# The last 20 experts' first tiles put at the end and scattered by addition into three accumulators

**Profile.** How to read it: one execution, slowest core, us unless ns; L and a number is a source line. 1 busy time by engine, 2 the same in 40 slices (tenths; PEclk the granted TensorE clock), 3 DMA queues, 4 the chain that set the end, 5 groups by cost and what they waited for, 6 DMA issues and landing times.

```text
span 544.4 us, 10312 instructions
## 1 busy us (share of the span) xinstructions
PE 477.7 (88%) x2735; PEld 387.3 (71%) x2735; DVE 354.8 (65%) x1166; ACT 332.3 (61%) x1020; POOL 241.4 (44%) x255
## 2 busy tenths in 40 slices
PE   0887999999989799999998556999999999999865
PEld 0366768887768677878875435899998999989621
DVE  4859688387397489479679455566666656666432
ACT  4358776878667779777987622455555555555400
POOL 1336202001011562101568667676667766665710
PEclk9989999999989999999999868999999999999999
DMA  7930893000030210200286234999999999994398
GB/s 277 422 110 20 279 335 93 1 1 1 2 78 1 79 69 13 77 2 0 80 284 250 88 100 140 323 402 398 398 397 386 395 397 398 396 374 169 124 356 260
DMA packets 71128, 108.54 MB, mean 199 GB/s; under 512 B 10186, under 2 KB 49303, under 8 KB 70560
## 3 DMA queue, kind: packets, MB, share of 16 engines
q1 hardware_dynamic: 61904, 90.93, 47.4%
q0 software_dynamic: 9168, 16.95, 8.5%
HBM read 81.31 MB, written 34.77 MB: 213 GB/s over the span
## 4 chain that ended last, share of the span: by engine, by line
PE 57%; DVE 16%; ACT 9%; DMA 6%; issue 5%; POOL 4%; SPq 2%; POOLq 0%; DVEq 0%; ACTq 0%
PE ps L1358 14%; PE ps L1378 9%; PE ps L1131 9%; PE ps L1253 6%; DVE lg L882 3%; ACT lg L616 3%; PE ps L1127 2%; PE ps L1129 2%; PE ps L1128 2%; PE ps L1176 2%; ACT lg L559 2%; POOL slot_rows L467 2%; SPq L409 2%; PE ps L1234 2%; DMA pairs<-pair_rows 2%
## 5 line engine op out<-in xcount | busy, mean ns | idle before, releaser
L545 POOL DMA_INDIRECT pair_rows<-eout,dest x127 | 125.8, 990 | 56.9 <-DVE dest L1102 45.9
L1358 PE MATMUL ps<-wts,xg 128*128 128x192 f32 x508 | 105.2, 330 | 0.0
L1358 PEld LDWEIGHTS ps<-wts,xg 128*128 128x128 f32 x508 | 81.0, 193 | 0.1
L744 ACT ACTIVATE sact<-ps 128x96 f32<-128x96 f32 x127 | 31.8, 251 | 78.1 <-PE ps L1358 77.6
L1378 PE MATMUL ps<-wts,aT 96*128 96x256 f32 x254 | 76.0, 381 | 0.0
L1099 DVE COPY xg<-ps 128x256 f32<-128x256 f32 x127 | 53.9, 425 | 30.9 <-PE ps L1131 30.4
L616 ACT ACTIVATE lg<-lg,mneg 128x128 f32<-128x128 f32 (+1 forms) x128 | 56.4, 443 | 24.5 <-DVE mneg L882 24.4
L1112 DVE SCALAR_TENSOR_TENSOR aact<-sact,xrow,ps 128x96 f32<-128x96 f32 x127 | 39.9, 314 | 47.3 <-ACT sact L744 47.0
L467 POOL DMA_INDIRECT slot_rows<-rows,pair_slot x48 | 48.0, 1000 | 34.7 <-DVE hit L947 22.0
L1131 PE MATMUL ps<-ident,xrow 128*128 128x128 f32 x254 | 50.1, 278 | 11.6 <-DMA xrow<-slot_rows 11.6
L1253 PE MATMUL ps<-oT,wo_sb 128*128 128x256 f32 x256 | 58.3, 381 | 1.4 <-ACT oT L559 1.4
(11 more groups left out here) (195 smaller groups left out, 1040.6 us busy)
## 6 DMA issues: line engine op xcount, KB each, us to landing
wts<-in_experts_dram SPq DMA_DIRECT2D x127, 320.0 KB, 9.3
xrow<-slot_rows SPq DMA_DIRECT2D x127, 130.0 KB, 8.7
slot_rows<-zero SPq DMA_DIRECT2D x1, 8320.0 KB, 28.1
pairs<-pair_rows SPq DMA_DIRECT2D x16, 512.0 KB, 8.0
wT<-in_wq_t_dram SPq DMA_DIRECT2D x1, 2048.0 KB, 9.0
wq_raw<-in_wq_l_dram SPq DMA_DIRECT2D x1, 2048.0 KB, 16.6
wo_sb<-in_wo_l_dram SPq DMA_DIRECT2D x1, 2048.0 KB, 12.7
bm<-bias_rows SPq DMA_DIRECT2D x4, 512.0 KB, 3.5
```

The lines of the kernel that those rows point to most:

```text
L545: nc.gpsimd.indirect_dma_start(out=pair_d, out_offset=bass.IndirectOffsetOnAxis(ap=dest[:, t:t + 1], axis=0), in_=eout[t % NOUT][:], in_of ...
L1358: ins = nc.tensor.matmul(ps[:, 2 + u % 2, 0:I2], xg[u % 3][:, cc, :], wts[u % NBUF][:, cc * I2:(cc + 1) * I2], start=(cc == 0), stop=(cc = ...
```

**Old kernel.**

| what | before |
|---|---|
| median of 3 runs (lowest, highest) | 544.68 us (542.70, 546.98) |
| the profiled execution: its time, its span | 546.25 us, 544.4 us |
| PE, DVE, ACT, POOL busy | 477.7, 354.8, 332.3, 241.4 us |
| queue of plain DMAs; queue of indirect DMAs | 90.93 MB; 16.95 MB |
| zero fill of `slot_rows`: size, issued at, issue to landing | 8320 KB, 56.0 us, 28.1 us |
| second batch's mask loads issued; third batch's | 86.3 to 87.7 us; 149.2 to 151.0 us |
| DMA share busy, 100 to 130 us | 0.00 |
| row sends to `slot_rows`, issue to landing, median (300 to 350 us) | 2.5 us |
| scatters to `pair_rows`: count, time of one issue, first and last | 127, 0.98 us, 336.9 and 518.3 us |
| reads of the picks: count, size, landing (least, median, most) | 16, 512 KB, 2.2, 4.7, 8.9 us |

**Task.**

```python
probs = softmax(x2_gated @ gate_weight.T)
routing_weights, selected = top_k(probs, 8)          # normalised; 1024 tokens, 8192 picks
for e in range(64):                                   # 256 -> 2 x 96 -> 256
    gate, up = split(h @ wgu[e])
    final += combine[:, e][:, None] * ((silu(gate) * up) @ wd[e])
out = x2 + final
```

**Patch.** The first tiles of the last 20 experts, not 8, are placed at the end. The last 20 tiles no longer write their rows to `pair_rows` but are added, by scatters that accumulate in memory, into three `acc_rows` of 1 MB, each scatter behind the third before it. For that each row carries the token's number in a further column. As `pair_rows` is no longer written whole, it and the three accumulators are zeroed early. The eight picks are read while the last 20 tiles are worked, one pick for every two tiles; the three accumulators are read at the end. The adding is split 5 token blocks for DVE and 3 for PE, not 4 and 4, and both take 11 terms, not 8.

```diff
-        HELD = NE - TOPK
+        LATE, NACC = 20, 3
+        HELD, SETTLED = NE - LATE, TILES - LATE
+        SLOWER, DB = 2, 5
+        filled = 1 + 16 * (2 + NACC)
         SEQ = list(range(HELD)) + list(range(NE, TILES)) + list(range(HELD, NE))
...
+                if b == 1:
+                    for d in [pair_d] + acc_d:
+                        rows_of = d.rearrange("(a p) c -> p a c", p=P)
+                        sp.dma_start(rows_of, zero[:, 0:C].unsqueeze(1).to_broadcast(rows_of.shape)).then_inc(zeroed, 16)
...
+            for i in range(NOUT):
+                sp.wait_ge(scattered[i], 16 * len(range(i, SETTLED, NOUT)))
+            parts = (slice(0, DB), slice(DB, NTB))
+            by_block = lambda d: d.rearrange("(b p) c -> p b c", p=P)
             for r in range(TOPK):
-                last = TILES - TOPK + r
-                for i in range(NOUT) if r == 0 else [last % NOUT]:
-                    sp.wait_ge(scattered[i], 16 * len(range(i, last + 1, NOUT)))
-                k = TOPK - 1 - r
+                sp.wait_ge(out_copied, SETTLED + SLOWER * (r + 1))
                 for h in range(2):
...
+                    sp.dma_start(pairs[r][:, parts[h]], by_block(pair_d[r * NT:(r + 1) * NT])[:, parts[h]]).then_inc(wts_ld[2 * r + h], 16)
+            sp.wait_ge(dn_done, TILES)
+            for i in range(NACC):
+                last = max(t for t in range(SETTLED, TILES) if (t - SETTLED) % NACC == i)
+                for t in range(last, SETTLED - 1, -NACC):
+                    sp.wait_ge(scattered[t % NOUT], 16 * (t // NOUT + 1))
+                for h in range(2):
+                    sp.dma_start(accs[i][:, parts[h]], by_block(acc_d[i])[:, parts[h]]).then_inc(rows_ld[2 * i + h], 16)
...
-                    pool.wait_ge(zeroed, 17)
+                    pool.wait_ge(zeroed, filled)
...
-                nc.gpsimd.indirect_dma_start(
-                    out=pair_d, out_offset=bass.IndirectOffsetOnAxis(ap=dest[:, t:t + 1], axis=0),
-                    in_=eout[t % NOUT][:], in_offset=None, bounds_check=NPAIR - 1, oob_is_err=False).then_inc(scattered[t % NOUT], 16)
+                off = bass.IndirectOffsetOnAxis(ap=dest[:, t:t + 1], axis=0)
+                if t < SETTLED:
+                    nc.gpsimd.indirect_dma_start(out=pair_d, out_offset=off, in_=eout[t % NOUT][:], in_offset=None,
+                                                 bounds_check=NPAIR - 1, oob_is_err=False).then_inc(scattered[t % NOUT], 16)
+                else:
+                    if t - NACC >= SETTLED:
+                        pool.wait_ge(scattered[(t - NACC) % NOUT], 16 * ((t - NACC) // NOUT + 1))
+                    nc.gpsimd.indirect_dma_start(out=acc_d[(t - SETTLED) % NACC], out_offset=off, in_=eout[t % NOUT][:], in_offset=None,
+                                                 bounds_check=NT - 1, oob_is_err=False,
+                                                 compute_op=ALU.add).then_inc(scattered[t % NOUT], 16)
...
             for r in range(TOPK):
                 dve.wait_ge(wts_ld[2 * r], pair_landing(r, 0))
-                ins = V.tensor_tensor(x2tm[:, 0:HB], x2tm[:, 0:HB], pairs[r][:, 0:HB], ALU.add)
-                if r + 1 < TOPK:
+                link(V.tensor_tensor(x2tm[:, 0:DB], x2tm[:, 0:DB], pairs[r][:, 0:DB], ALU.add))
+            for i in range(NACC):
+                dve.wait_ge(rows_ld[2 * i], acc_landing(i, 0))
+                ins = V.tensor_tensor(x2tm[:, 0:DB], x2tm[:, 0:DB], accs[i][:, 0:DB], ALU.add)
+                if i + 1 < NACC:
                     link(ins)
```

More of the change, by code:

```diff
@@ L59, in adaln_attn_ffn @@
     slot_d = nc.dram_tensor("slot_rows", [NE * CAP, RW], F32, kind="Internal").ap()
+    acc_d = [nc.dram_tensor(f"acc_rows{i}", [NT, C], F32, kind="Internal").ap() for i in range(3)]
     pair_d = nc.dram_tensor("pair_rows", [NPAIR, C], F32, kind="Internal").ap()
@@ L212, in adaln_attn_ffn @@
         assert r1 + 5 * 8 * KIB <= 206 * KIB
+        accs = [at(f"accs{i}", [P, NTB, C], proj_base + 8 * KIB * i) for i in range(3)]
+        assert 3 * 8 * KIB <= NBUF * EW * 4
         pairs = [at(f"pairs{r}", [P, NTB, C], 8 * KIB * r if r < 3 else r1 + 8 * KIB * (r - 3)) for r in range(TOPK)]
@@ L317, in adaln_attn_ffn @@
         pair_landing = lambda r, h: 16 * (len(range(2 * r + h, TILES, NBUF)) + 1)
+        acc_landing = lambda i, h: 16 * (len(range(2 * i + h, TILES, NBUF)) + 1)
         COLS_AT = 8
-        HELD = NE - TOPK
+        LATE, NACC = 20, 3
+        HELD, SETTLED = NE - LATE, TILES - LATE
+        SLOWER, DB = 2, 5
+        filled = 1 + 16 * (2 + NACC)
         SEQ = list(range(HELD)) + list(range(NE, TILES)) + list(range(HELD, NE))
+        pe_blocks = [slice(i, min(i + 2, NTB)) for i in range(DB, NTB, 2)]
         block = ctx.enter_context(nc.Block())
@@ L402, in _ @@
                     load_rows(s, bass.ds(r, P))
+            for i in range(NOUT):
+                sp.wait_ge(scattered[i], 16 * len(range(i, SETTLED, NOUT)))
+            parts = (slice(0, DB), slice(DB, NTB))
+            by_block = lambda d: d.rearrange("(b p) c -> p b c", p=P)
             for r in range(TOPK):
-                last = TILES - TOPK + r
-                for i in range(NOUT) if r == 0 else [last % NOUT]:
-                    sp.wait_ge(scattered[i], 16 * len(range(i, last + 1, NOUT)))
-                k = TOPK - 1 - r
+                sp.wait_ge(out_copied, SETTLED + SLOWER * (r + 1))
                 for h in range(2):
-                    sp.dma_start(pairs[r][:, h * HB:(h + 1) * HB],
-                                 pair_d[k * NT + h * HB * P:k * NT + (h + 1) * HB * P].rearrange("(b p) c -> p b c", p=P)
-                                 ).then_inc(wts_ld[2 * r + h], 16)
+                    sp.dma_start(pairs[r][:, parts[h]], by_block(pair_d[r * NT:(r + 1) * NT])[:, parts[h]]).then_inc(wts_ld[2 * r + h], 16)
[6 more added lines that the diff above has]
+                    sp.dma_start(accs[i][:, parts[h]], by_block(acc_d[i])[:, parts[h]]).then_inc(rows_ld[2 * i + h], 16)
             out_t = out.rearrange("b (j p) c -> p (b j) c", p=P)
             sp.wait_ge(y_ready, 1)
-            sp.dma_start(out_t[:, 0:HB], x2tm[:, 0:HB]).then_inc(stored, 16)
-            for i in range(2):
+            sp.dma_start(out_t[:, 0:DB], x2tm[:, 0:DB]).then_inc(stored, 16)
+            for i, blocks in enumerate(pe_blocks):
                 sp.wait_ge(y_copied, i + 1)
-                sp.dma_start(out_t[:, HB + 2 * i:HB + 2 * i + 2], pairs[0][:, HB + 2 * i:HB + 2 * i + 2]).then_inc(stored, 16)
+                sp.dma_start(out_t[:, blocks], pairs[0][:, blocks]).then_inc(stored, 16)
             sp.wait_ge(stored, 48)
@@ L452, in masks, with number @@
                                             pattern=[[0, KV], [-1, P]], channel_multiplier=1).then_inc(bm_ready, 1)
+            def number(t, r):
+                nc.gpsimd.iota(r[:, :, C + 2], pattern=[[0, TOPK]], base=t * P, channel_multiplier=1,
+                               allow_small_or_imprecise_dtypes=True)
+                return nc.gpsimd.iota(r[:, :, C + 1], pattern=[[NT, TOPK]], base=t * P, channel_multiplier=1,
+                                      allow_small_or_imprecise_dtypes=True)
             def number_rows(t):
@@ L457, in number_rows @@
                     pool.wait_ge(sent[t % 2], sent_ahead(t))
-                nc.gpsimd.iota(r[:, :, C + 1], pattern=[[NT, TOPK]], base=t * P, channel_multiplier=1,
-                               allow_small_or_imprecise_dtypes=True).then_inc(ids_set, 1)
+                number(t, r).then_inc(ids_set, 1)
                 pool.wait_ge(ids_set, t + 1)
@@ L528, in _ @@
                 pool.wait_ge(sent[t % 2], sent_ahead(t))
-                nc.gpsimd.iota(rows[t % 2][:, :, C + 1], pattern=[[NT, TOPK]], base=t * P, channel_multiplier=1,
-                               allow_small_or_imprecise_dtypes=True).then_inc(ids_set, 1)
+                number(t, rows[t % 2]).then_inc(ids_set, 1)
             pool.wait_ge(ids_set, NTB)
@@ L754, in _ @@
                     copy(eout[d % NOUT][:], ps[:, 6 + d % 2, 0:C]).then_inc(out_copied, 1)
-            for i in range(2):
+            for i, blocks in enumerate(pe_blocks):
+                n = blocks.stop - blocks.start
                 act.wait_ge(pe_folded, i + 1)
-                copy(pairs[0][:, HB + 2 * i:HB + 2 * i + 2], ps[:, i, :].rearrange("p (b c) -> p b c", b=2)).then_inc(y_copied, 1)
+                copy(pairs[0][:, blocks], ps[:, i, 0:n * C].rearrange("p (b c) -> p b c", b=n)).then_inc(y_copied, 1)
         @block.vector
@@ L1091, in tile_table @@
                     V.tensor_scalar(to_dump[:, NE:TILES], valid[:, NE:TILES], 1.0, dump_p[:, 0:1], ALU.is_lt, ALU.mult).then_inc(cols_read, 1)
+            id_col = lambda s: C + 1 if s < SETTLED else C + 2
             for s in range(TILES + 1):
@@ L1101, in _ @@
                         dve.wait_ge(cols_read, 2)
```

(16 more changed lines are left out.)

**Estimate beforehand.** It took DMA behind the expert tiles to set the end: last scatter issued by 519.3, landed 521.8, accumulators read by 532.8, then 5.2 us gave 538; 1 us for slowed scatters made 539 us, range 533 to 556.

**Effect.** Change in run time: +2.7%.

The change made the kernel slower: 560.4 us in the median of 10 runs (555.78 to 562.72) against 545.15 us (542.70 to 546.98), a ratio of 1.0267 with a 95% interval of 1.0232 to 1.0301. The profiled execution after took 558.89 us, with a span of 557.1 us.

The account below looks back on a forecast made before the run.

Parts of the forecast that it names:

- the last landing: After the last scatter's issue by 519.3 us: landed about 2.5 us later, the row sends' median, at 521.8.
- The accumulating scatters keep nearly the experts' pace: Last twenty tiles: 1.0 us issue and 3.4 us average landing, waiting on the third before, cost 1 us over seven rounds.
- The path to the other side: Last twenty scatters: landings of 7.28 us, seven rounds of 8.3 us, 562 us in all; slower by over 1% had 0.30.
- The moved reads and the shorter end: 8 MB of pick reads move beside the tiles; behind the last scatter, three accumulators take 2 + 9 us, the end 5.2 us.
- The zero fill costs nothing: After 88 us, where queues are empty: some 11 MB of extra zero fill, about 40 us, counted as nothing.
- The pace of the moved reads: Pick reads beside the last tiles: paced over two tiles each, 2.8 us for 1 MB, while DMA stands half idle.

**Why the prediction was wrong.**

The forecast was 539 us, in a range of 533 to 556; the time was 560.4 us. The forecast was a sum of four steps. One of them failed, and the last landing was sized too small by 1.3 us.

**The accumulating scatters keep nearly the experts' pace: this step failed.** It took 1.0 us for the issue of each and 3.4 us for its landing, of which the wait on the third before would make a delay of 1 us over the last twenty tiles (0.2 us in each of seven rounds is 1.4 us). Measured, the last scatter started 19.2 us later than before (537.53 against 518.30 us). Both numbers of the step were too small. The issue took 1.56 us, and with 0.30 us between two that is 1.86 us a scatter against 1.41 us a tile, so the scatters fall behind without any wait. The landing took 7.1 us while the picks were read and 3.1 to 3.7 us on the chain of waits after that, so a round of three took 8 us against 4.2 us of tiles. How the step put the two together was off as well: a landing is counted from the start of its issue, so the 1.0 us was in it already, and what comes on top is 0.8 us from a landing to the next start (landed at 513.40, next start at 514.23 us).

**The slower time has two causes of about equal size. One is the wait of each accumulating scatter on the third before it, with landings lengthened to 7.1 us by the very reads that the change puts beside them. The other is what accumulating itself costs, above all 1.56 us for an issue in place of 0.98 us.**

| kernel | last 20 scatters, start to start | from the first of them to the end of the span | median time |
|---|---|---|---|
| before | 28.4 us | 54.5 us | 545.2 us |
| changed | 47.7 us | 67.3 us | 560.4 us |
| changed, with eight accumulators, of which three are read | 38.5 us | 58.6 us | 550.5 us |
| changed, with plain scatters into three buffers | 41.4 us | 59.1 us | 548.4 us |
| changed, with plain scatters into eight buffers, of which three are read | 28.3 us | 50.6 us | 541.3 us |
| changed, with the reads behind the scatters | 37.5 us | 81.4 us | 570.8 us |

When the last four of these were timed, the kernel before took 544.2 to 544.4 us. With eight accumulators, eight scatters can be under way and the wait on the third before is gone; all 20 issues then followed each other with 0.30 us between, so the dearer issue alone sets the 38.5 us. With plain scatters the addition is gone. From the first of the last twenty to the end, the wait accounts for 8.7 us when it is taken away first and 8.5 us when second, accumulating for 8.2 and 8.0 us. The medians give 9.9 or 7.1 us to the wait and 12.0 or 9.2 us to accumulating. But the profiled executions of both kernels with plain scatters began the last twenty at 487.5 and 487.7 us, the others at 489.8 to 490.4 us, and had this lead before 180 us, long before the scatters in question; some 2 us of the medians' differences may therefore not belong to accumulating. With both causes gone the scatters take as long as before the change.

That the reads lengthen the landings is shown with and without the addition. Accumulating, a landing on the chain of waits took 7.1 us beside the reads, 3.1 to 3.7 us after them, and 3.0 to 3.7 us where the reads came behind the scatters; plain, 5.9 to 6.3 us beside them and 2.1 to 2.4 us after. And without the reads the same wait on the third before costs nothing from the fifth scatter on: they started every 1.86 us. The Trainium skill, "DMA: Bandwidth & Descriptors", section "Queues, rings and completion order", states that each DMA engine goes round-robin between the queues that have work for it, and changes only at the end of a packet. The runs agree as far as they go: the scatters were slowed and not starved, for eight in flight went on every 1.86 us beside the same reads. How the added 3 to 4 us divide between the waiting for a turn and a memory that answers later was not measured.

**The path to the other side** was named with 562 us: landings as at the loaded end before, 7.28 us, in seven rounds of 8.3 us. The landing and the round were nearly right, 7.1 and 8 us, though the round was made up of the landing and 1.0 us of issue, and is the landing and 0.8 us to the next start. Not all rounds were of that kind: the first 12 scatters took 32.5 us (489.79 to 522.24), and the other 8 went at the pace of their issue, so that the last one landed at 541.3 and not at 546 us. That 562 us is so near the measured time is in part luck: the 3 us between the profiled span and the median made up for most of that difference, and the dearer issue, which sets the pace of the last 8, had not been counted. The fault was to give the 7.28 us, the one landing of a scatter beside reads that the chain of waits showed, the smaller chance, and to put the median of 2.5 us of sends without such reads into the sum. The 2.5 us were too small for the last landing too: it took 3.8 us.

**The moved reads and the shorter end: this step held.** Behind the last landing the forecast had 11 us for the three accumulators and 5.2 us to the end. The last scatter into the first accumulator, started at 535.67, landed at 539.34 us and let the first read go at 539.40; the last scatter, started at 537.53, landed at 541.3 us, and the next read went at 541.32. SyncE, DVE and PE after:

```profile
539.40 5.92 SPq L429 DMA_DIRECT2D accs<-acc_rows  x6
...
550.70 1.49 DVE L1151 TENSOR_TENSOR x2tm<-x2tm,accs 128x1280 f32<-128x1280 f32 x1 [1.27 <-DMA accs<-acc_rows]
...
551.65 0.50 PEld L1417 LDWEIGHTS ps<-accs,ident 128*128 128x128 f32 x2 [0.56 <-DMA accs<-acc_rows]
```

The last accumulator half is there at 551.65 us, 10.3 us after the last landing, and the end comes 5.4 us later, at 557.1. The chain of waits gives the last stretch to PE as one piece of 6.91 us, but the row of the weight loads shows PE waiting for the reads in it up to 551.65 us, so it is the reads that set it.

**The zero fill costs nothing: this held.** The 11 MB were issued from 89.7 us and filled the empty stretch, where the DMA share of 100 to 130 us went from 0.00 to 0.90, and the first of the last twenty scatters starts at the same time as before within 0.2 us.

**The pace of the moved reads** was about as forecast: 8 MB issued in 25.5 us (493.83 to 519.31), against 2.8 us a pick or 22.4 us in all. They were done long before the accumulators: DVE had added the last of them by 529.9 us and then idled 15.3 us. The stretch of 490 to 504 us that they were to fill was not evenly half idle, though. Its 0.49 was a mean: the DMA engines were 0.99 busy at 492 to 496 us, 0.17 at 496 to 500 and 0.02 at 500 to 504. And the landings of 2.2, 4.7 and 8.9 us in the table for the reads of the picks take in the output stores from the same tile; the view of the reads alone has 7.2, 8.0 and 8.9 us.

**What to carry to other kernels.**

A transfer that must wait for an earlier one turns that one's landing time into throughput: take the landing, as it is under the load that will run beside it, add the step to the next start (0.8 us here), divide by the number under way, and compare with the pace of the producer. Here that was 8 us by three, 2.7 us, against 1.41 us a tile. If a change fills idle DMA time, take the landings of the loaded stretch for every short transfer in it, not those of the quiet one. And price an accumulating scatter by its own issue, for it took 1.56 us here where the plain one took 0.98 us; with 0.30 us between two, at 1.41 us a tile, that alone decides whether it keeps up.

**What the runs showed of the hardware that was not expected.**

- The issue of an indirect scatter of 128 rows of 1 KB took 0.98 us on GpSimd when plain and 1.56 us when accumulating, all else equal. The software queue's packets rose from 9168 to 11088 with the same 16.95 to 16.96 MB, which is 96 more for each of the 20 scatters.
- Accumulating made a landing about 1 us longer, 0.58 us of it the longer issue, both beside reads (7.1 against 5.9 to 6.3 us) and without them (3.1 to 3.7 against 2.1 to 2.4 us).
- Some issues on GpSimd were longer: up to 2.75 us accumulating, up to 2.14 us plain, 1.67 us once before the change. In the changed kernel all of them (517.96, 524.16 and 527.02 us) lie in the stretch in which DVE adds the picks, 517.69 to 529.87 us, and the one of before (516.33) beside the first such addition (515.91). In every run, each of the longer issues overlapped such an add, and where the reads and adds came behind the scatters all 20 issues took 1.55 to 1.60 us. The reads alone did not do it: in the changed kernel they ran from 493.83 us on, and the issues before the first add took 1.55 or 1.56 us. The Trainium skill, "SBUF — State Buffer", section "SBUF: two separate sides", states that a DVE instruction with two inputs in SBUF contends with a GpSimd instruction that reads SBUF. These adds are of that kind and the places agree, but not every issue beside an add was longer: one at 522.24 us, beside the adds almost throughout, took the usual 1.56 us, as did one at 512.66 us with eight accumulators. No run took the adds away and nothing else, so the cause stays open.
- TensorE, stopped by the full `eout` buffers, was granted less of its clock: it was busy for 2.78 and 1.59 us of the 4 us from 508 and from 512 us, and the granted clock was 0.83 at 512 to 516 us, 0.50 at 524 to 528, which is 1.2 GHz of 2.4, and 1.00 again at 532. It idled once more from 537.5 to 546.1 us, waiting for the accumulators, and was granted 0.75 at 540 to 544 us and 0.50 at 544 to 552. The Trainium skill, "TensorE: Matmul & The Clock Gate", section "Part 1: The HAM clock gate", states that the array is clocked at half when it has been idle and has no level between half and full; the windows agree with 0.50 and 1.00 as the two ends. In the changed kernel it bears little on the time, as the last reads set the end: 5.4 us from the last read to the end against 5.2 us before.
